# Settling the attention sums of a two-layer macaron block through one block per turn, stored as high and low halves, with the output projection run on from the drain

## The chip, the cores and the metric

One core of a Trainium2 chip runs one program. The metric is the device time of that program in microseconds (us); lower is better. The core has a matrix engine (TensorE, PE in the profile; its weight loads are PEld), a vector engine (DVE), a scalar engine (ACT), GpSimd (POOL), and an engine that here only issues DMAs (SyncE, SP). DMAs run on 16 DMA engines and are ordered only by semaphores.

## The reference, cut to what matters

```python
x = L0_attn_data                                   # (8, 256, 512): 2048 tokens
x = x + 0.5 * _L0_ffn_ref(_layernorm(x), W, bias, A, Bf, coeffs, scales)      # one 512x512 product
x = x + _L0_attn_ref(_layernorm(x), weight, mask)                             # one masked 512x512 product
x = x + 0.5 * _L0_ffn_ref(_layernorm(x), ...)
x = x + 0.5 * _L1_ffn_ref(_layernorm(x), w_gate_up, w_down)                   # silu gate
x = x + _L1_attn_ref(_layernorm(x), ...)
x = x + 0.5 * _L1_ffn_ref(_layernorm(x), w_gate_up, w_down)

def _L1_attn_ref(x, Wq_down, Wq_up, Wq_rope, Wkv_down, Wk_up, Wv_up, Wk_rope, Wo):
    N_HEADS, HEAD_DIM, ROPE = 128, 4, 64           # 8 batches of 256 tokens
    q_c, k_c, v_c = ...                            # (b, s, 128, 4), through a latent of 64
    q_r = (x @ Wq_rope).reshape(b, s, N_HEADS, ROPE)
    k_r = x @ Wk_rope                              # shared by the heads
    scores = (einsum('bqhd,bkhd->bhqk', q_c, k_c) + einsum('bqhd,bkd->bhqk', q_r, k_r)) / sqrt(68)
    out = einsum('bhqk,bkhd->bqhd', softmax(scores), v_c)
    return out.reshape(b, s, 512) @ Wo
```

All is float32. Nearly every product on TensorE is made of three: each operand is split in a high half (float32r) and a low half (the rest), and high x high, low x high and high x low are summed (`split_products`, lines 52 to 56).

## The kernel before, in words

The 2048 tokens are 16 tiles of 128, in 4 groups (`G`) of 4 tiles (`GT`), 512 tokens a group. There are three program blocks with a barrier between them.

**Block A** (lines 573 to 670) runs the three one-product layers and then the first gated feed-forward. Its weights `ffw` come in 22 pieces of 128 x 768 through the two slots of `RAW`; POOL splits each piece into `WH` and `WL` (`split_piece`, lines 542 to 554), the last 6 of them when the products of the linear layers are through, and only then makes the next `inverse_root` (lines 335 to 340), which DVE needs (`offsets`) in chunk 5 of the first group of the feed-forward.

**Block B** (lines 1339 to 1371) first projects queries, keys and values (`project_*`), then walks the attention in 256 units (`UNITS`): a unit is a pair of heads and a group of tokens. A step starts one unit and works on six others in different phases; 8 steps are a turn (`TURN`), 32 turns (`TURNS`) and one turn of drain are written by `steps` (lines 1097 to 1107). In step k SP (`sync_step`) copies the queries of unit k-1, loads keys and queries of unit k from `exk` and `exq` (6 DMAs), stores the row of maxima of unit k-2 and, in odd steps, the sums of two units as 4 DMAs from `OSB` to `att`. PE (`pe_step`) turns the maxima of unit k-2, computes scores for maxima of unit k-1 (line 1210, it waits for the loads of the last step), queries of unit k, P x V of unit k-5 and scores of unit k-3. ACT makes exponentials, POOL their low halves (`PL`, line 1181) and the copy of the values into `VST`, DVE the maxima (line 1310), the copy to `OSB` (line 1321) and the low halves of the queries. Every engine runs its steps strictly in the written order.

P x V leaves four rows for each head and dimension: the parts from the high, middle and low value terms, and the sum of exponentials. **Settling** turns them into the numerator over the denominator, for 4 heads a turn: SP loads 4 blocks from `att` in step 7 (`load_terms`, lines 1037 to 1048), POOL adds in steps 1 and 2 of the next turn and multiplies in step 3, DVE inverts the denominators in step 1 (line 1058), SP stores the quotient to `att_n` in step 6 (`store_quotient`, line 1050). In the drain, DVE splits the raw output weight `Wo` (`split_output_weight`, lines 1024 to 1032), ACT and DVE split the first parts of the output input (`output_high`, `output_low`).

**Block C** (lines 1380 to 1487) settles the last 4 heads, multiplies the attention output with `Wo` (16 parts, group x 128 rows, each split by ACT and DVE after a load of 256 KB through 6 slots), adds it to the residual `X`, reloaded from `x_mid` by 4 DMAs of 1 MB in SP's queue, and runs the second gated feed-forward. 16 of its 22 weight pieces may be split before the output products are done.

Of the kernel before, what the change touches and what calls it, by code (L numbers as in the profile page):

```python
# [33 lines left out]
WOR_AT = 3 * 2048 + G * 2 * GW + G * S  # L34
# [24 lines left out]
def build(nc, x, wT, mwT, maskT, a_er, b_er, coef, scal, bias, ffw, wdown, wqu, wku, wvu, wrope, wo, out):  # L59
    ctx = ExitStack()  # L60
    with ctx:
# [10 lines left out]
        att = nc.dram_tensor("att", (H, OR, TOK), F32).ap()  # L72
        att_n = nc.dram_tensor("att_n", (H, HD, TOK), F32).ap()
# [24 lines left out]
        sbuf(set_a, "gap", [P, D], F32)  # L98
# [45 lines left out]
        VA = sbuf(set_b, "VA", [P, NT, H, VR], BF16)  # L144
# [17 lines left out]
        sbuf(late, "l_skip", [P, WOR_AT], F32)  # L162
        WOR = sbuf(late, "WOR", [P, DC * D], F32)
        sbuf(late, "l_skip2", [P, HH_AT - WOR_AT - DC * D], F32)
        HNUM = sbuf(late, "HNUM", [P, 4, D], F32)
# [376 lines left out]
        def split_piece(pool, s, raw_in, n, piece, flip=0):  # L542
# [26 lines left out]
            "ex_ps", "ex_high", "ex_low", "v_high", "v_rest", "v_mid", "v_low"))  # L569
        x_in = [sem(f"x_in{n}") for n in range(2)]  # L570
        ex_stored = [sem(f"ex_stored{n}") for n in range(4)]

        with nc.Block() as block:
            @block.sync
            def _(sp):
# [3 lines left out]
                sp.wait_ge(sa["raw_read"], len(todo))  # L579
                sp.wait_ge(sa["residual"], FF0)  # L580
# [9 lines left out]
            def _(pool):  # L590
# [13 lines left out]
                for k in range(2 * L0_AT // CW, len(todo)):  # L604
                    split_piece(pool, sa, raw_in, k, todo[k])
                for n in range(LG + 1, LG + G):
                    inverse_root(pool, sa, n)
# [89 lines left out]
        def project_pool(pool):  # L697
# [12 lines left out]
            nc.gpsimd.memset(VST[:, :, :, VR:OR], 1.0).then_inc(m["vst_init"], 1)  # L710
# [6 lines left out]
        def values_low(pool, g):  # L717
            for n in range(GT * g, GT * (g + 1)):
                rest = VREST[:, n % 4, :].rearrange("p (h d) -> p h d", d=HD)
                pool.wait_ge(sp1["v_rest"], n + 1)  # L720
                nc.gpsimd.tensor_scalar(VA[:, n, :, HD:2 * HD], rest, 1.0, 1.0, ALU.mult,
                                        ALU.mult).then_inc(sp1["v_mid"], 1)
                pool.wait_ge(sp1["v_mid"], n + 1)
                nc.gpsimd.tensor_tensor(VA[:, n, :, 2 * HD:VR], rest, VA[:, n, :, HD:2 * HD],
# [15 lines left out]
        def project_dve(dve):  # L740
# [27 lines left out]
            def values_rest(g, t):  # L768
                n = GT * g + t
                dve.wait_ge(sp1["v_high"], n + 1)  # L770
                if n >= 4:
                    dve.wait_ge(sp1["v_low"], n - 3)
                nc.vector.tensor_tensor(VREST[:, t, :].rearrange("p (h d) -> p h d", d=HD),  # L773
                                        ex_bank(NEX + t).rearrange("p (h d) -> p h d", d=HD),
                                        VA[:, n, :, 0:HD], ALU.subtract).then_inc(sp1["v_rest"], 1)

# [52 lines left out]
        def project_act(act):  # L829
# [46 lines left out]
            for g in range(G):  # L876
# [18 lines left out]
                for t in range(GT):  # L895
                    act.wait_ge(sp1["ex_ps"], NOUT * g + NEX + t + 1)
                    nc.scalar.copy(VA[:, GT * g + t, :, 0:HD],
                                   ex_bank(NEX + t).rearrange("p (h d) -> p h d", d=HD)).then_inc(sp1["v_high"], 1)
# [272 lines left out]
        def pool_step(pool, i, k):  # L1171
# [13 lines left out]
            if settled_turn(i):  # L1185
                if k in (1, 2):
                    add_terms(pool, i, k)
                elif k == 3:
                    divide_terms(pool, i)
# [353 lines left out]
```

## Time and profile before

| | |
|---|---|
| median of 3 runs | 2815.87 us (2815.36 to 2816.61) |
| the profiled execution: its own time, its span | 2812.98 us, 2811.2 us |
| granted clock of TensorE, mean | 0.988 of full speed |
| PE busy | 2700.0 us, 96% |
| DVE, ACT, POOL busy | 59%, 58%, 54% |
| block A; block B with the drain; block C | to 563 us; to 2382 us; to the end |

A busy row counts time in which the engine has an instruction in work; matmuls overlap, so a row's mean is longer than the distance between two. In a timeline row the bracket tells how long the engine stood idle before it and which work ended the wait. The chain that ended last is followed back from the end of the run; it names what released each step. 2812.98 - 2811.2 = 1.8 us lie around the span, and the profiled execution is 2.9 us under the median.

### The profile page before, as it was taken

Reading aid. Unit: us, or ns where it says so; the run is one execution under the profiler, and the core shown is the slowest. Engines: PE = TensorE matmul, PEld = TensorE weight load, DVE = VectorE, ACT = ScalarE, POOL = GpSimd, SP = SyncE. Lnnn points to the kernel's source line nnn. Section 1 sums busy time; section 2 is a strip of 40 time slices with the busy share of each in tenths; the row PEclk is TensorE's granted clock in tenths of the full one; section 3 lists DMA queues with packets and bytes.
Section 4 is the critical chain, followed back from the end, with each engine's and each line's share of the span. In section 5 each row is a group of like instructions: output and inputs, shape, how many; then the busy total and the mean of one; then the engine's idle time right before and its main releaser. Section 6 shows DMA issues by size and latency. Waiting matters only on the chain.

```text
span 2811.2 us, 55337 instructions
## 1 busy us (share of the span) xinstructions
PE 2700.0 (96%) x16052; PEld 2113.2 (75%) x16052; DVE 1654.4 (59%) x2829; ACT 1620.5 (58%) x2000; POOL 1528.9 (54%) x1156
## 2 busy tenths in 40 slices
PE   7999999978999999999999999999999997999999
PEld 5878888856777777777777777777777775788887
DVE  7862222276777776777677677777777776422221
ACT  3331222165777777777777777777777776221221
POOL 2450000035777777777778777777777786620000
PEclk9999999989999999999999999999999998999999
DMA  3120000054333333333333333333333334500000
GB/s 131 56 63 13 15 15 15 1 210 131 81 88 88 88 84 84 93 83 84 91 84 84 94 79 88 91 83 85 91 83 87 89 88 112 181 29 15 15 15 15
DMA packets 134713, 212.39 MB, mean 76 GB/s; under 512 B 32513, under 2 KB 71425, under 8 KB 134146
## 3 DMA queue, kind: packets, MB, share of 16 engines
q1 hardware_dynamic: 134658, 211.68, 27.9%
q8 instruction: 31, 0.51, 0.1%
q14 instruction: 24, 0.20, 0.0%
HBM read 97.26 MB, written 46.14 MB: 51 GB/s over the span
## 4 chain that ended last, share of the span: by engine, by line
PE 54%; SPq 10%; issue 6%; DVE 4%; DMA 3%; ACT 2%; POOL 1%; DVEq 0%; ACTq 0%; POOLq 0%
PE psum L54 11%; PE psum L55 11%; PE psum L56 11%; PE psum L1210 8%; PE psum L1270 5%; PE psum L1269 5%; PE psum L1249 3%; SPq L1047 2%; SPq L1168 2%; DMA X<-exq 2%; SPq L1142 1%; DVE MXS L1310 1%; SPq L1137 1%; SPq L1144 1%; SPq L1135 1%
## 5 line engine op out<-in xcount | busy, mean ns | idle before, releaser
L1181 POOL TENSOR_TENSOR PL<-PB,PH 128x1024 f16<-128x1024 f32 x512 | 1087.6, 2144 | 385.5 <-ACT PH L1283 381.4
L1310 DVE TENSOR_REDUCE MXS<-psum 128x2 f32<-128x512 f32 x1024 | 654.6, 679 | 30.1 <-PE psum L1210 30.1
L1283 ACT CAST PH<-PB 128x1024 f16<-128x1024 f32 x512 | 535.8, 1046 | 46.9 <-ACT PB L1280 5.2
L1280 ACT ACTIVATE PB<-psum 128x1024 f32<-128x1024 f32 x512 | 523.0, 1022 | 7.5 <-POOL PL L1181 1.1
L1210 PE MATMUL psum<-K,X 72*128 72x256 f32 x2048 | 383.0, 307 | 27.6 <-DMA X<-exq 22.1
L54 PE MATMUL psum<-XAH,WRH 128*128 128x512 f32 x1024 | 405.5, 396 | 1.7 <-DVE VREST L773 1.4
L1270 PE MATMUL psum<-X,K 128*128 128x512 f32 x1024 | 406.7, 397 | 0.0
L55 PE MATMUL psum<-XAH,WRL 128*128 128x512 f32 x1024 | 405.8, 396 | 0.0
L1269 PE MATMUL psum<-X,K 89*128 89x512 f32 x1024 | 405.6, 396 | 0.0
L56 PE MATMUL psum<-XAL,WRH 128*128 128x512 f32 x1024 | 403.1, 394 | 0.0
L1210 PEld LDWEIGHTS psum<-K,X 72*128 72x128 f32 x2048 | 277.0, 189 | 132.8 <-issue 81.1
L490 ACT ACTIVATE SG<-psum 128x512 f32<-128x512 f32 x88 | 52.6, 598 | 515.3 <-PE psum L56 515.3
L510 DVE TENSOR_TENSOR HF<-psum,SG 128x512 f32<-128x512 f32 x88 | 60.9, 692 | 482.6 <-ACT SG L490 482.6
L1292 ACT CAST X<-psum 64x512 fp32r<-64x512 f32 x256 | 148.8, 581 | 327.0 <-PE psum L56 327.0
L340 POOL TENSOR_TENSOR rstd<-veps,minus_half 128x4 f32<-128x4 f32 x24 | 26.8, 1116 | 557.4 <-DVE veps L327 548.4
L1326 DVE TENSOR_TENSOR X<-psum,X 64x512 fp32r<-64x512 f32 x256 | 174.8, 683 | 250.0 <-ACT X L1292 250.0
L54 PE MATMUL psum<-XTH,WH 128*128 128x512 f32 x704 | 275.1, 391 | 3.2 <-DVE XTL L377 3.2
L55 PE MATMUL psum<-XTH,WL 128*128 128x512 f32 x704 | 275.3, 391 | 0.0
L56 PE MATMUL psum<-XTL,WH 128*128 128x512 f32 x704 | 275.3, 391 | 0.0
L1270 PEld LDWEIGHTS psum<-X,K 128*128 128x128 f32 x1024 | 194.7, 190 | 47.3
L1269 PEld LDWEIGHTS psum<-X,K 89*128 89x128 f32 x1024 | 195.0, 190 | 44.7 <-issue 0.4
L1321 DVE COPY OSB<-psum 128x256 f32<-128x256 f32 x256 | 108.1, 422 | 203.4 <-PE psum L1249 203.4
(134 smaller groups left out, 4275.0 us busy)
## 6 DMA issues: line engine op xcount, KB each, us to landing
X<-X SPq DMA_DIRECT2D x256, 256.0 KB, 2.9
RAW<-in_ffw SPq DMA_DIRECT2D x44, 384.0 KB, 3.1
WRAW<-in_wrope SPq DMA_DIRECT2D x64, 256.0 KB, 3.1
att<-OSB SPq DMA_DIRECT2D x512, 32.0 KB, 1.6
b_xn<-att SPq DMA_DIRECT2D x128, 128.0 KB, 2.4
exq<-X SPq DMA_DIRECT2D x16, 512.0 KB, 4.0
exk<-X SPq DMA_DIRECT2D x16, 512.0 KB, 3.7
K<-exk SPq DMA_DIRECT2D x256, 32.0 KB
```

Of the source, the lines that this page charges most:

```text
L54: nc.tensor.matmul(out, hi_w, hi_x, start=first, stop=False)
L55: nc.tensor.matmul(out, lo_w, hi_x, start=False, stop=False)
L56: return nc.tensor.matmul(out, hi_w, lo_x, start=False, stop=last)
L1181: nc.gpsimd.tensor_tensor(PL[:, k % 2, half_at], PB[:, b, :], PH[:, k % 2, half_at], ALU.subtract).then_inc(m["p_low"], 1)
L1210: last = nc.tensor.matmul(MX[j % 2][:, S * q:S * (q + 1)], X1[0:HI_ROWS, t1, h, S * b + P * q:S * b + P * (q + 1)], K1[0:HI_ROWS, GW * t1 ...
L1269: nc.tensor.matmul(both, K1[0:KROW + 1, ks], X1[0:KROW + 1, t3, :, qs], start=True, stop=False)
L1270: last = nc.tensor.matmul(both, K2[:, ks], X2[:, t3, :, qs], start=False, stop=True)
L1280: nc.scalar.activation(PB[:, b, :], ST[b], ACT.Exp, scale=SC).then_inc(m["exps"], 1)
L1283: nc.scalar.copy(PH[:, slot, 1024 * b:1024 * (b + 1)], PB[:, b, :]).then_inc(m["p_high"], 1)
L1292: nc.scalar.copy(X1[0:ROPE, tg, 0, :], QR[0:ROPE, :]).then_inc(m["q_high1"], 1)
L1310: nc.vector.tensor_reduce(MXS[:, (k - 1) % 2, 2 * j:2 * j + 2], MX[j % 2].rearrange("p (q n) -> p q n", q=2), AXX, ALU.max).then_inc(m["ma ...
L1326: nc.vector.tensor_tensor(X2[0:ROPE, tg, 0, :], QR[0:ROPE, :], X1[0:ROPE, tg, 0, :], ALU.subtract)
```

## The change

1. **Layout.** `att` is stored by chunk of 256 tokens, head, dimension, term, and `VA` and `VST` keep the three value terms of a dimension next to each other, so that the four terms of a row lie side by side. `load_terms` is then one DMA of 512 KB with 4 KB pieces that are 2 MB apart from chunk to chunk, in place of 4 DMAs of 128 KB.
2. **Steps.** The load moves from step 7 to step 6, the two adds from steps 1 and 2 of the next turn to step 7, the inversion from step 1 to step 7, the multiplication from step 3 to step 1. New on POOL: a rounding to the high half in step 1, a subtraction for the low half in step 2. SP stores both halves (256 KB, was 128 KB) in step 3 (was 6).
3. **Wo** is split in block A by POOL in 4 rounds (load 256 KB, two POOL operations, two stores), after the 22 pieces and before the next `inverse_root`, and lies in DRAM as `wo_s`. In the drain its two halves are loaded.
4. **The output stage** follows in the same block, with no barrier. The halves of the attention output are loaded straight into `ot`; ACT and DVE split nothing. PE makes the first three quarters of group 0 in step 3 of the drain, before P x V of the last unit, and of group 1 in step 4 behind it. `X` is reloaded by 4 DMAs that ACT issues after the last P x V. The transposes of the first feed-forward group stand between the products of group 3. The new buffers cover chunks 3 to 10 of `WH`, so 6 pieces, not 16, may be split before the output products end.

```diff
-        att = nc.dram_tensor("att", (H, OR, TOK), F32).ap()
-        att_n = nc.dram_tensor("att_n", (H, HD, TOK), F32).ap()
+        att = nc.dram_tensor("att", (TC, H, HD, NTERM, TS), F32).ap()
+        att_n = nc.dram_tensor("att_n", (2, H * HD, TOK), F32).ap()
+        wo_s = nc.dram_tensor("wo_s", (2, P, DC * D), F32).ap()
...
-        VA = sbuf(set_b, "VA", [P, NT, H, VR], BF16)
+        VA = sbuf(set_b, "VA", [P, NT, H * HD, NV], BF16)
...
+                for c in range(DC):
+                    pool.wait_ge(wos["loaded"], 16 * (c + 1))
+                    nc.gpsimd.tensor_scalar(wo_high[:, :], RAW[:, 0, 0:D], 1.0, 1.0, ALU.mult,
+                                            ALU.mult).then_inc(wos["split"], 1)
+                    pool.wait_ge(wos["split"], 2 * c + 1)
+                    nc.gpsimd.tensor_tensor(RAW[:, 1, 0:D].bitcast(F32R), RAW[:, 0, 0:D], wo_high[:, :],
+                                            ALU.subtract).then_inc(wos["split"], 1)
                 for n in range(LG + 1, LG + G):
                     inverse_root(pool, sa, n)
...
-            for h in range(4):
-                sp.dma_start(terms[32 * h:32 * (h + 1), :, :], att[bass.ds(i * 4 + (h - 4), 1)].rearrange(
-                    "h (e d) (c n) -> (h d c) e n", e=NTERM, c=TC)).then_inc(o["terms_in"], 16)
+            sp.dma_start(terms[:, :, :],
+                         att[:, bass.ds(i * 4 - 4, 4)].rearrange("c h d e n -> (h d) c (e n)")
+                         ).then_inc(o["terms_in"], 16)
...
+        def store_settled(sp, i):
+            sp.wait_ge(o["quotients"], i * 3 - 3)
+            sp.dma_start(att_n[:, bass.ds(i * 16 - 32, 16), :].rearrange("e q (c n) -> (q c) e n", c=TC),
+                         terms[:, 1:3, :]).then_inc(o["settled"], 16)
...
+            nc.gpsimd.tensor_scalar(terms[:, 1, :].bitcast(F32R), terms[:, 0, :], 1.0, 1.0, ALU.mult,
+                                    ALU.mult).then_inc(o["quotients"], 1)
+
+        def low_terms(pool, i):
+            pool.wait_ge(o["quotients"], i * 3 - 4)
+            nc.gpsimd.tensor_tensor(terms[:, 2, :].bitcast(F32R), terms[:, 0, :], terms[:, 1, :].bitcast(F32R),
+                                    ALU.subtract).then_inc(o["quotients"], 1)
...
+            if tail(i, k, 1):
                 sp.wait_ge(m["q_ps"], UNITS)
-                sp.dma_start(WOR[:, :], wo).then_inc(o["wo_in"], 16)
...
+                for e in range(2):
+                    sp.dma_start(WO[e][:, :].bitcast(F32), wo_s[e]).then_inc(o["wo_in"], 16)
+                sp.wait_ge(o["settled"], 16 * (AHEAD * 32 // 4))
+                for g in range(2):
+                    load_ot(sp, g, 0, AHEAD, ot_in[g])
+            if k == 3 and from_turn(i, 2):
+                store_settled(sp, i)
+            if k == 6 and from_turn(i, 1):
                 load_terms(sp, i)
...
+            if k == 1 and from_turn(i, 2):
+                divide_terms(pool, i)
+            if k == 2 and from_turn(i, 2):
+                low_terms(pool, i)
+            if k == 7 and from_turn(i, 1):
+                add_terms(pool, i)
...
+            if tail(i, k, 3):
+                out_early(pe, 0)
+            if tail(i, k, 4):
+                out_early(pe, 1)
...
+            for k, piece in enumerate(ctodo):
+                if k == 4:
+                    inverse_root(pool, sc, 0)
+                if k == 6:
+                    pool.wait_ge(sc["products"], NT)
+                split_piece(pool, sc, craw_in, k, piece)
...
+                    if g == G - 1 and t >= 2:
+                        pe.wait_ge(sc["residual"], GT * (g - 1) + GT)
+                        transpose(pe, sc, t - 2, t - 2, XN[:, t % 2, :], None)
...
+            act.wait_ge(m["pv"], UNITS)
+            for g in range(G):
+                act.dma_start(X[:, GT * g:GT * (g + 1), :], x_mid[GT * g:GT * (g + 1)].rearrange("t p d -> p t d")
+                              ).then_inc(cx_in[g], 16)
```

## Rows read from the trace of the kernel before

**Rows 1.** The page: busy time and share of the span by engine

```profile
PE 2700.0 (96%) x16052; PEld 2113.2 (75%) x16052; DVE 1654.4 (59%) x2829; ACT 1620.5 (58%) x2000; POOL 1528.9 (54%) x1156
```

**Rows 2.** PE's timeline, steps 1, 2 and 3 of a turn: start, us, work, wait before

```profile
1506.03 0.27 PE L1227 MATMUL psum<-ident,MXS 128*8 128x128 f32 x1
1507.03 0.73 PE L1210 MATMUL psum<-K,X 72*128 72x256 f32 x4 [0.72 <-DMA X<-exq]
...
1513.47 0.27 PE L1227 MATMUL psum<-ident,MXS 128*8 128x128 f32 x1
...
1515.92 0.29 PE L1249 MATMUL psum<-PH,VST 128*32 128x256 f16 x4 [0.31 <-DVE NM L1305]
...
1520.61 0.27 PE L1227 MATMUL psum<-ident,MXS 128*8 128x128 f32 x1
...
1527.07 0.27 PE L1227 MATMUL psum<-ident,MXS 128*8 128x128 f32 x1
```

**Rows 3.** The chain that ended last, its loads of queries: first and last of 29

```profile
757.34 1.57 DMA X<-exq
...
2252.64 1.73 DMA X<-exq
```

**Rows 4.** SP's timeline, steps 3, 4, 6, 7 of that turn, and the drain

```profile
1523.64 0.70 SPq L1148 DMA_DIRECT2D X<-NM  x1
...
1530.24 0.28 SPq L1144 DMA_DIRECT2D X<-exq  x1
...
1543.88 0.40 SPq L1053 DMA_DIRECT2D att_n<-b_xn  x1
...
1550.52 1.92 SPq L1047 DMA_DIRECT2D b_xn<-att  x4
1552.71 1.86 SPq L1168 DMA_DIRECT2D att<-OSB  x4
...
2357.85 0.67 SPq L1148 DMA_DIRECT2D X<-NM  x1
```

**Rows 5.** DVE's timeline, the inversion of step 1

```profile
1513.72 1.74 DVE L1058 RECIPROCAL b_xn<-b_xn 128x256 f32<-128x256 f32 x1
```

**Rows 6.** POOL's timeline, the second add, after the low halves of step 2

```profile
1519.46 0.73 POOL L1065 TENSOR_TENSOR b_xn<-b_xn 128x256 f32<-128x256 f32 x1
```

**Rows 7.** PE's timeline from the drain to the second feed-forward

```profile
2368.68 0.29 PE L1249 MATMUL psum<-PH,VST 128*32 128x256 f16 x4 [0.97 <-POOL PL L1181]
...
2377.51 0.40 PE L1249 MATMUL psum<-PH,VST 128*32 128x256 f16 x4 [8.21 <-DVE OSB L1321]
...
2412.73 0.80 PE L54 MATMUL psum<-WH,XTH 128*128 128x512 f32 x1 [3.50 <-DVE X L1466]
...
2433.73 0.39 PE L56 MATMUL psum<-WL,WH 128*128 128x512 f32 x1
...
2439.19 0.53 PE L54 MATMUL psum<-XTH,WH 128*128 128x512 f32 x1 [1.40 <-DVE XTL L377]
```

**Rows 8.** Busy time by stretches of 5 us, then PEclk, DMA share, GB/s

```profile
2375.00:2380.00 5.00, 1.04 (x16) 0.52 (x16) 4.47 (x8) 0.00 (x0) 0.42 (x1) 0.50 0.00 0
...
2400.00:2405.00 5.00, 5.00 (x24) 4.14 (x23) 1.39 (x2) 0.81 (x2) 0.00 (x0) 1.00 1.03 391
```

**Rows 9.** The chain that ended last, its DMAs after the last P x V

```profile
2384.63 3.34 DMA b_xn<-att
...
2390.91 3.87 DMA att_n<-b_xn
...
2398.39 12.31 DMA HNUM<-att_n
```

**Rows 10.** POOL's timeline, block A, first group of the feed-forward

```profile
234.34 1.42 POOL L340 TENSOR_TENSOR rstd<-veps,minus_half 128x4 f32<-128x4 f32 x1 [26.16 <-DVE veps L327]
```

**Rows 11.** DVE's timeline, the same group, chunk 5

```profile
239.23 0.15 DVE L332 SCALAR_TENSOR_TENSOR nbias<-mv,rstd 128x4 f32<-128x4 f32 x1
```

**Rows 12.** Groups of instructions: the low half of a weight piece | busy, mean ns

```profile
L550 POOL TENSOR_TENSOR WL<-RAW,WH 128x768 fp32r<-128x768 f32 x44 | 84.6, 1922 | 3.7
```

More of the change, by code:

```diff
@@ L33 @@
 WD_AT = HH_AT + 2 * GW
-WOR_AT = 3 * 2048 + G * 2 * GW + G * S
+OUT_AT = RAW_AT + 2 * D + CW + 3 * CW
+OUT2_AT = OUT_AT + NI * CW
 TC = 8
@@ L569, in build @@
             "ex_ps", "ex_high", "ex_low", "v_high", "v_rest", "v_mid", "v_low"))
+        wos = dict((n, sem("wo_" + n)) for n in ("loaded", "split", "stored"))
         x_in = [sem(f"x_in{n}") for n in range(2)]
@@ L1034, in settled_turn, with load_ot @@
-        def settled_turn(i):
-            return not isinstance(i, int) or i >= 2
+        o = dict((n, sem("o_" + n)) for n in ("terms_in", "recip", "sums", "quotients", "settled", "wo_in"))
+        ot_in = [sem(f"o_ot_in{g}") for g in range(G)]
+        def load_ot(sp, g, c0, c1, signal):
+            for e in range(2):
+                sp.dma_start(ot[g][e][:, c0:c1, :].bitcast(F32), att_n[e, P * c0:P * c1, GW * g:GW * (g + 1)].rearrange(
+                    "(c p) n -> p c n", p=P)).then_inc(signal, 16)
@@ L1037, in load_terms, with from_turn @@
+        def from_turn(i, first):
+            return not isinstance(i, int) or first <= i <= TURNS
         def load_terms(sp, i):
@@ new lines, in out_dve, with add_projection @@
+        def out_dve(dve):
+            def add_projection(g, t):
+                if t == 0:
+                    dve.wait_ge(cx_in[g], 16)
+                dve.wait_ge(sc["products"], GT * g + t + 1)
+                nc.vector.tensor_tensor(xtile(GT * g + t), out_bank(g, t), xtile(GT * g + t),
+                                        ALU.add).then_inc(sc["residual"], 1)
+            dve.sem_inc(sc["low"], NT)
+            for g in range(2):
+                for t in range(GT):
+                    add_projection(g, t)
+            dve.wait_ge(sc["residual"], GT)
+            moments(dve, sc, 0, [X[:, t, :] for t in range(GT)])
+            offsets(dve, sc, 0)
+            for g in range(2, G):
+                for t in range(GT):
+                    add_projection(g, t)
+            for t in range(GT):
+                low_half(dve, sc, NT + t, t, xt(XTL, t), xt(XTH, t))
+            with dve.Fori(0, G - 1) as g:
+                ffn_dve(dve, sc, g * GT + NT, g, g * GT + GT, g + 1, g * GT, g * GT + GT, True, g * GT + 2 * GT)
+            ffn_dve(dve, sc, 2 * NT - GT, G - 1, 0, 0, NT - GT, 0, False, 0)
```

310 lines of the change are left out of this document (113 added, 197 removed).

## The prediction

> **What bounds the kernel now.** The page's first part comes first: PE is busy for 96% of the span [rows 1], so an edit can only give what PE idles, and the question is where that is. The next view is PE's own timeline over one turn of the attention loop. Each step begins with the turning of the maxima, so the distance of those rows is the length of a step: 1506.03 to 1513.47 is 7.44 us, 1513.47 to 1520.61 is 7.14, 1520.61 to 1527.07 is 6.46 [rows 2]. 6.46 us is the undisturbed step, filled with matmuls from end to end; two of the eight steps of a turn are longer. In the first, step 1, PE stands 0.72 us for a load of queries; the step is 0.98 us too long. In the second, step 2, P x V waits 0.31 us for the row of maxima that DVE makes, and the step is 0.68 us too long. The chain that ended last shows the load of queries as a link once a turn, 29 times from 757.34 to 2252.64 [rows 3]: (2252.64 - 757.34) / 28 = 53.40 us a turn, against 8 x 6.46 = 51.68. A turn loses 1.72 us, of which 0.68 is step 2 and 1.04, in the mean, the load.
>
> Whose fault the load is, SP's timeline tells. In step 7 SP issues the 4 settling loads, 1.92 us from 1550.52, and right behind them the 4 stores of sums, 1.86 us from 1552.71 [rows 4]; the loads of step 0 stand behind both. In step 3 only the stores are there, the last load of step 4 is issued at 1530.24, and with the 1.57 us that such a load takes to land [rows 3] it is there at 1531.8, while PE asks at about 1533.6: 1.8 us of cover. Whose fault step 2 is, DVE's timeline tells: the inversion, 1.74 us, at the end of step 1 [rows 5].
>
> The other idle stretch is the drain with the output stage, from the third-last P x V to the second feed-forward, read from PE's timeline [rows 7]. P x V of the last unit waits 8.21 us for DVE, which splits Wo; the barrier comes after it; then products run; PE stands again before 2412.73, behind a load of 256 KB that took 12.31 us [rows 9]; the products end at 2434.1 and the feed-forward begins at 2439.19.
>
> **The loop, part by part.** *Settling load* to step 6, one DMA. It takes the slot where the store of the quotient stood, at 1543.88 [rows 4], between stores of sums that have landed and step 7 with its own; nothing of settling is left in step 7. Step 0 then looks like step 4, which does not stall: the load's 1.04 us a turn go, 29 x 1.04 = 30.2, and some 0.3 in the last turn, which has a smaller one. **-30.5 us.** What is late next: PE itself. The data are needed by POOL and DVE at the end of step 7, some 9 us after the issue; landing took 3.3 us for the last of 4 DMAs [rows 9], so 5 us of cover. Three times that landing time would use it up.
>
> *Store of both halves* to step 3. It is a wait and an issue in front of the sums' stores, with the loads of step 4 behind it. The wait: the low half is made by POOL at the end of step 2, where the second add stands now, until 1520.19 [rows 6]; SP comes by after its row of maxima, at 1524.34 [rows 4]. 4.1 us of cover. The issue: 0.40 us [rows 4], against the 1.8 us of step 4. Nothing, and 1.4 us are left.
>
> *POOL's operations*: two adds in step 7, product and rounding in step 1, subtraction in step 2, none longer than 0.73 us [rows 6]. At most 1.5 us a step, and POOL is busy 54% of the time [rows 1]; its low halves of step k are read more than 2 us later. Nothing. The new stride in the copy to `VST` has no row; between nothing and double the work it stays in the same idle time. Nothing.
>
> *Inversion* to step 7: the same 1.74 us in the same place of a step [rows 5]. Step 0 instead of step 2 is 0.68 us too long. No change. Bounds: the turn's whole 0.68 gone (-20 us in 30 turns), which nothing in the row speaks for, and doubled by POOL's adds beside it (+20); I take the row at its word.
>
> **Block A.** Wo's split goes into POOL's idle 26.16 us before the next root at 234.34 [rows 10]; POOL is free from 208.2 (234.34 - 26.16). A round is a load (some 3 us to land), two POOL operations (2 us by the weight pieces, whose low half of 768 columns takes 1.9 us [rows 12], less for 512), and two stores (some 3 us with their issue). Four rounds without the last stores are 29 us: POOL ends at 237 and has the root at 238.5. DVE asks at 239.23 [rows 11], and behind DVE PE has another chunk's first products of 24 x 0.23 = 5.6 us. **0 us**, up to +3 if a round takes 10 us. The projections see a memset more of a fraction of a microsecond: 0 to +0.5.
>
> **The drain and output stage.** All in the times of the trace of before. *Loads.* SP has issued the row of maxima of step 1 of the drain by 2358.5 [rows 4] and then queues 2 x 1 MB of Wo, 2 x 0.75 MB for group 0, 2 x 0.75 MB for group 1. At the 391 GB/s of the busiest stretch [rows 8], Wo and group 0 (3.67 MB) need 9.4 us plus some 2 to land: 2370. Group 1 lands at 2374.
> *Early products.* P x V of the last unit but one is at 2368.68 [rows 7]. Then 27 products of group 0 wait for 2370 and hold up P x V of the last unit. 87 products from 2412.73 to 2433.73, the first 7 at the lower clock, give 0.227 us each at full clock ((2433.73 - 2415.78) / 79). The clock granted in the drain is 0.50 [rows 8], and nothing raises it before the products begin; at about 0.43 us for the first 14 and 0.23 for the rest, they take 9 us: 2379. So the last P x V is at 2379, not 2377.51: +1.5. DVE's split, which held it, is gone, and early products stand in its place. Bounds: full clock throughout (2376.3) and a late load (2382).
> *Chain to the last quarter.* From there: copy and stores 2.2 us, landing 2, load of 512 KB 4.5, adds beside the inversion 1.8, product, rounding and subtraction 2.3, store 4 (3.87 [rows 9], now twice the bytes), load of the last quarter 3.8, about 21 us: 2400.9. PE fills 10.5 us of it with 45 products and idles 10. The barrier is not in it, ACT's and DVE's splitting neither.
> *Rest.* 24 products for the last quarters with some at the lower clock, 7.6 us; 96 for groups 2 and 3, 22.3 us with two transposes: 2431.4, before 2434.1. Their loads, 5.2 MB, take 13.5 us at 391 GB/s from 2397, so they are in time. Behind the last product two transposes are left, not four: 3.5 us to the feed-forward, was 5.1. It begins at 2434.9 rather than 2439.2: **-4.3 us**. Bounds -9 and +10, as the chain comes out.
>
> *ACT's reload of X*, 4.2 MB in 10.8 us, runs beside the chain. In SP's own queue a DMA stood behind three such loads for 12.31 us [rows 9]; no row shows a DMA of ACT. I take half the bandwidth for the chain's DMAs, 2 to 3 us in the landing times above; standing wholly behind it would be up to 10.8. The Trainium skill (DMA: Bandwidth & Descriptors, "Queues, rings and completion order") has each DMA engine go round-robin between the queues of SP and ACT, packet by packet, which gives the first; a single first-in-first-out order would make the stage come out some 8 us later.
>
> *Second feed-forward.* 16 pieces after the last product instead of 6. A piece is some 3.1 us (0.9 + 1.9 [rows 12] and its load): a chunk of two pieces 6.2 us against PE's 36 x 0.23 = 8.4. 16 pieces are 50 us; the next root is then ready 51 us after the last product, DVE asks in chunk 5, 3.5 + 46 = 50 us after it, and PE has 5 us of other work. 0, up to +2.
>
> **Sum.** -30.5 + 0 - 4.3 = -34.8 on 2812.98 gives 2778.2; with the median 2.9 us over that execution, **2781 us**.
>
> **The rivals.** (a) *The output stage loses.* A DMA wait takes the barrier's place: the early products late, or the chain behind X's reload. For it: twice the bytes, and the 12.31 us. Against: 391 GB/s are there. +8 to +10 instead of -4.3: 2795; anything between is 2789 to 2800. Chance 0.22. (b) *The stall only moves.* Settling has as much to do as before; the extra DMA volume or POOL's adds bring back about 1 us a turn, elsewhere. Against: the covers of 1.4, 4.1 and 5 us. 2812 to 2816, within 0.2%. Chance 0.04. (c) *SP is held in step 3*, slower. SP issues in order; if the low half comes after 1524.34 + 1.4 = 1525.7, the loads of step 4 are late. A POOL running one step behind has it at about 1527.3: 1.6 us a turn, 30 turns, +48 for the lost cover, less 35: about 2829. It decides from 5.5 us of delay. Against: the add in that very place ends at 1520.19 [rows 6]. Chance 0.04. (d) *More*: the inversion finds room in step 0, or the drain runs at full clock: 2760 to 2772. Chance 0.06.
>
> **How the numbers follow.** The forecast, 2772 to 2789, has 0.64; (a) 0.22; (b) 0.04; (c) 0.04; (d) 0.06. The range 2772 to 2796 takes in the forecast and most of (a), with the bounds of block A. Faster by over 0.2% (5.6 us, about what a measurement can tell from no change) are forecast, (a) and (d): 0.92. Within: 0.04. Slower: 0.04.
>
> **What would show it.** Turns of 52.4 us; no idle time of PE for a load of queries; one step of 7.1 us in a turn, now step 0. The first early products at about 9.4 us after SP's loads are queued, the last P x V behind them, PE idle some 10 us before the last quarters, the feed-forward 4 us nearer to the last full step. A turn of 53 us or more, a wait of POOL's root in block A (a root later than 239.2), or a feed-forward that begins more than 80 us after the row of maxima of step 1 of the drain (now 2439.19 - 2357.85 = 81.3; forecast 77) would make the sum wrong.

## The result and the profile after

The changed kernel takes 2797.43 us (median of 4 runs, 2793.32 to 2798.68); the kernel before, beside it, 2815.61 us. The ratio is 0.9933 [0.9921, 0.9945]: faster by 18.2 us, about half of the 34.8 us forecast, and 1.4 us above the upper end of the range, a miss smaller than the 5.4 us between the fastest and the slowest of its own four runs. The profiled execution took 2798.68 us, its span 2796.9 us at a granted clock of 0.984; that is 14.3 us less span than before, and the comparison of the traces below is made against these 14.3 us.

Busy time by engine, which answers to [rows 1]:

```profile
PE 2699.3 (97%) x16052; PEld 2118.1 (76%) x16052; DVE 1634.1 (58%) x2805; ACT 1617.1 (58%) x1984; POOL 1577.6 (56%) x1228
```

PE does the same work in the same time; what changed is idle time. **The loop** came out as forecast. PE's timeline, steps 7, 0 and 1 around a turn's border (start, us, work, wait before), answers to [rows 2]:

```profile
1538.79 0.27 PE L1245 MATMUL psum<-ident,MXS 128*8 128x128 f32 x1
...
1545.26 0.27 PE L1245 MATMUL psum<-ident,MXS 128*8 128x128 f32 x1
1547.61 0.29 PE L1267 MATMUL psum<-PH,VST 128*32 128x256 f16 x4 [0.22 <-DVE NM L1324]
1552.40 0.27 PE L1245 MATMUL psum<-ident,MXS 128*8 128x128 f32 x1
1558.86 0.27 PE L1245 MATMUL psum<-ident,MXS 128*8 128x128 f32 x1
```

1545.26 to 1552.40 is the one step of 7.14 us, now step 0; all others are 6.46, and no product waits for a load of queries any more. From the opening row of the first full turn with settling, 759.76, to that of the drain, 2330.77 (below), 30 turns take 1571.0 us, 52.37 a turn (before, from 752.16 to 2353.07, 1600.9 us, 53.36 a turn). SP's timeline, steps 3 and 6, answers to [rows 4]:

```profile
1516.84 0.44 SPq L1038 DMA_DIRECT2D att_n<-b_xn  x1
...
1536.39 0.65 SPq L1031 DMA_DIRECT2D b_xn<-att  x1
```

Both halves are stored with no wait of SP in step 3, and the settling load costs SP 0.65 us in step 6 where step 7 had 1.92.

**Block A.** POOL's timeline, first and last round of Wo and the root, which answers to [rows 10]:

```profile
216.33 0.62 POOL L623 TENSOR_SCALAR wo_high<-RAW 128x512 fp32r<-128x512 f32 x1 [3.06 <-DMA RAW<-in_wo]
...
241.64 0.62 POOL L623 TENSOR_SCALAR wo_high<-RAW 128x512 fp32r<-128x512 f32 x1 [6.39 <-DMA RAW<-in_wo]
242.34 1.29 POOL L626 TENSOR_TENSOR RAW<-RAW,wo_high 128x512 fp32r<-128x512 f32 x1
243.60 1.01 POOL L346 TENSOR_TENSOR rstd<-veps,minus_half 128x4 f32<-128x4 f32 x1
```

A round takes (241.64 - 216.33) / 3 = 8.4 us. The root begins at 243.60 and is ready at 244.61, later than the 239.2 that the prediction had named as a sign of being wrong, and DVE does wait for it [rows 11]:

```profile
244.65 0.16 DVE L338 SCALAR_TENSOR_TENSOR nbias<-mv,rstd 128x4 f32<-128x4 f32 x1 [2.15 <-POOL rstd L346]
...
249.97 0.69 DVE L516 TENSOR_TENSOR HF<-psum,SG 128x512 f32<-128x512 f32 x1 [4.53 <-ACT SG L496]
```

The chunk products on DVE's timeline are at 241.81 and 249.97, 8.16 us apart, as far as in the kernel before (238.62 to 246.78): DVE had over 4 us of idle time behind, so the wait costs nothing.

**The projections** cost 4.4 us in this pair of traces. Groups of instructions, shapes apart (busy, mean ns of one | idle before, releaser):

```profile
L743 POOL TENSOR_SCALAR VA<-VREST 128x512 bf16<-128x512 f32 x16 | 16.9, 1059 | 41.1 <-DVE VREST L795 41.1
L918 ACT CAST VA<-psum 128x512 bf16<-128x512 f32 x16 | 14.5, 1069 | 0.0
```

In the kernel before the same two groups had a mean of 620 and 605 ns. The first exponentials come at 683.11 instead of 675.51: 7.6 us later, of which 3.2 were there before block B began. One pair is a rough measure here. From block B's first statistics to the row that opens the first step, the seven traces with this layout (this one and six below) take 102.7 to 105.9 us, and the seven that write runs of four take 97.2 to 99.2: no overlap, and 6.1 us apart in the mean.

**The drain and the output stage** lost what the forecast had them win. In the drain no unit starts any more, so its steps grow emptier. PE's timeline in the kernel before, the two rows that open steps 0 and 1 of the drain:

```profile
2353.07 0.27 PE L1227 MATMUL psum<-ident,MXS 128*8 128x128 f32 x1
2357.24 0.27 PE L1227 MATMUL psum<-ident,MXS 128*8 128x128 f32 x1
```

From 2353.07 to the second feed-forward at 2439.19 [rows 7] are 86.1 us. The same in the changed kernel:

```profile
2330.77 0.27 PE L1245 MATMUL psum<-ident,MXS 128*8 128x128 f32 x1
2333.21 0.41 PE L1267 MATMUL psum<-PH,VST 128*32 128x256 f16 x4 [1.70 <-DVE NM L1324]
...
2338.62 0.41 PE L1245 MATMUL psum<-ident,MXS 128*8 128x128 f32 x1
...
2353.10 0.77 PE L55 MATMUL psum<-WO,OT 128*128 128x512 f32 x1 [3.32 <-issue]
...
2361.26 0.29 PE L1267 MATMUL psum<-PH,VST 128*32 128x256 f16 x4
...
2390.21 0.80 PE L55 MATMUL psum<-WO,OT 128*128 128x512 f32 x1 [17.90 <-DMA OT<-att_n]
...
2424.85 0.50 PE L55 MATMUL psum<-XTH,WH 128*128 128x512 f32 x1 [1.40 <-DVE XTL L383]
```

2330.77 to 2424.85 are 94.1 us. The barrier and the 8.21 us wait for DVE's split are gone; in their place stands one wait of 17.90 us for the last quarter of the attention output. The chain that ended last says what it is made of, and answers to [rows 9]:

```profile
2364.71 5.67 DMA att<-OSB
2370.45 8.07 DMA b_xn<-att
2378.55 1.76 DVE b_xn L1043
...
2382.62 2.17 DMA att_n<-b_xn
```

Busy time by stretches of 5 us (PE, PEld, DVE, ACT, POOL, then PEclk, DMA share, GB/s), which answers to [rows 8]; the first lies in the early loads, the others in the chain:

```profile
2345.00:2350.00 5.00, 2.46 (x23) 1.19 (x21) 0.00 (x0) 4.51 (x5) 5.00 (x4) 1.00 0.97 367
...
2370.00:2375.00 5.00, 2.31 (x11) 1.57 (x9) 0.00 (x0) 0.00 (x0) 0.00 (x0) 1.00 1.05 401
...
2380.00:2385.00 5.00, 0.00 (x0) 0.00 (x0) 0.30 (x1) 0.00 (x0) 4.28 (x6) 0.50 0.15 52
```

While the 32 KB stores and the 512 KB load of the chain are under way the DMA engines run full; the bytes are mostly those of ACT's reload of `X`, issued from 2361.94 on. From its first product to the end, the second feed-forward takes 372.0 us in both.

The sum: +3.2 at the start, +4.4 projections, -29.9 loop (1600.9 less 1571.0), +8.0 drain and output: -14.3. The +3.2 is not the change's. Block B's first statistics are at 562.90 in the kernel before and 566.08 after, and in the twelve runs below, whose first block is that of one or the other, anywhere from 563.61 to 567.04; the two that run the old block A are at 563.79 and 567.04. In the pair of profiles 2.1 us of it are there by 50 us (the same instruction of DVE is at 49.91 and at 47.83), where PE's products between 36 and 39 us run at 0.43 us each and not at 0.23. So a span alone tells parts of this kernel to 3 us; the distances within a trace, used below as "drain" (from the row that opens its step 0 to the second feed-forward), tell them better. Three traces of the old drain, those of the kernel before and of the fifth and ninth runs, have 86.1 to 86.7 us; two of the new one, this and the third run, have 94.1 and 94.2.

### The profile page after: what moved, and what is told of

It reads as the page before. It is cut to its first block, busy times and chain, and to the rows that moved or that the text cites. A ratio compares the mean times of both kernels' runs of the same rounds, so it can differ in the third digit from the quotient of the medians.

```text
span 2796.9 us, 55183 instructions
## 1 busy us (share of the span) xinstructions
PE 2699.3 (97%) x16052; PEld 2118.1 (76%) x16052; DVE 1634.1 (58%) x2805; ACT 1617.1 (58%) x1984; POOL 1577.6 (56%) x1228
## 3 DMA queue, kind: packets, MB, share of 16 engines
q1 hardware_dynamic: 126674, 220.07, 29.9%
## 4 chain that ended last, share of the span: by engine, by line
PE 68%; DVE 4%; issue 3%; ACT 2%; DMA 2%; POOL 1%; DVEq 0%; SPq 0%; ACTq 0%; POOLq 0%
PE psum L55 13%; PE psum L56 13%; PE psum L57 13%; PE psum L1228 10%; PE psum L1288 7%; PE psum L1287 7%; PE psum L1267 4%; DVE MXS L1329 1%; PE psum L1245 1%; DVE X L1345 1%; ACT X L1314 1%; DMA XTL<-att_n 0%; DVE X L1347 0%; DMA exq<-X 0%; ACT VA L918 0%
```

## The experiments

All times are medians; the kernel before, beside each, was between 2815.0 and 2815.9 us. The runs are numbered in the order in which they stand here; the numbers are used below.

**Which of the waits in the output stage?** The first pair takes one suspect away each. *First run: P x V of the last unit ahead of the early products of group 0,* which go behind it in step 4:

```diff
-            if tail(i, k, 3):
+            if tail(i, k, 4):
                 out_early(pe, 0)
-            if tail(i, k, 4):
                 out_early(pe, 1)
```

> The changed kernel with one edit: in the drain PE makes the early output products of group 0 only behind P x V of the last unit. Theory (early products hold the last P x V, and the chain behind it sets the start of the feed-forward): the last P x V comes about 24 us after the last full step's end instead of 30.5, all of the settling chain moves with it, and the run is 6 to 7 us shorter than the changed kernel, about 2791. Rival (the chain waits for transfers that are queued at a fixed time, so nothing is won by starting it earlier): under 2 us.

Measured 2796.36 us (0.9928 [0.9912, 0.9945]), drain 92.5. The last P x V comes 27.8 us into the drain (30.5 in the changed kernel), not 24. Little came of it, by a wait that neither theory had. PE's timeline and the chain that ended last:

```profile
2357.74 0.40 PE L1267 MATMUL psum<-PH,VST 128*32 128x256 f16 x4 [8.87 <-DVE OSB L1339]
```

```profile
2347.98 9.10 DMA att<-OSB
```

A 32 KB store of sums, which takes 1.67 us in the drain of the old order (the fifth run below), took 9.10 us: it stands in SP's queue behind the 5.2 MB of Wo and of groups 0 and 1. `OSB` comes free only then, so DVE's copy is late, and PE with it. In the changed kernel this sat hidden behind the early products.

*Second run: the reload of `X` held until the settling load has landed:*

```diff
             act.wait_ge(m["pv"], UNITS)
+            act.wait_ge(o["terms_in"], 16 * TURNS)
```

> The changed kernel with one edit: ACT issues the reload of X only when the last settling load has landed. Theory (the reload's 4 MB, on ACT's queue, slow the stores of sums, 5.67 us to land, and the settling load, 8.07 us): the stores land in about 1.7 to 2 us, the load in about 3.5 to 4.5, the feed-forward begins 7 to 8 us earlier, about 2790. Rival (the settling load is slow because its 4 KB pieces are 2 MB apart): the load stays at 7 to 8 us and only the stores get faster, about 4 us won.

Measured 2793.92 us (0.9923 [0.9906, 0.9939]), drain 91.9. The chain that ended last:

```profile
2363.51 1.69 DMA att<-OSB
2365.28 4.70 DMA b_xn<-att
...
2374.08 6.77 DMA att_n<-b_xn
```

Store and load fall from 5.67 and 8.07 to 1.69 and 4.70: 7.4 us that ACT's reload cost them. The reload then falls on the store of the quotient, 6.77 us where it had been 2.17, so 4.6 come back. Holding the second queue's reload moves most of its delay to another transfer; the drain is 2.2 us shorter.

**Third run, the layout alone:** `VA` as before, three runs of four values, and only the copy to `VST` reordering them:

```diff
-        VA = sbuf(set_b, "VA", [P, NT, H * HD, NV], BF16)
+        VA = sbuf(set_b, "VA", [P, NT, H, VR], BF16)
...
-                nc.gpsimd.tensor_scalar(VA[:, n, :, 1], rest, 1.0, 1.0, ALU.mult,
+                nc.gpsimd.tensor_scalar(VA[:, n, :, HD:2 * HD], rest, 1.0, 1.0, ALU.mult,
...
-                    VA[:, GT * t2:GT * (t2 + 1), bass.ds(pair * 8, 8), :].rearrange("p t (h d) e -> p t h d e", h=2)
+                    VA[:, GT * t2:GT * (t2 + 1), bass.ds(pair * 2, 2), :].rearrange("p t h (e d) -> p t h d e", e=NV)
```

> The changed kernel with VA kept as in the kernel before, in runs of four values a term, and the copy into VST reading it with the stride instead. Theory (writes of single 2-byte values with gaps cost ACT 1069 ns for 605 and POOL 1059 for 620, on the projections' path): both fall back to about 0.6 us, the projections are 4.4 us shorter, about 2793. The copy into VST, now reading with a stride, may cost more than 266 ns; up to 0.8 us it stays under PE's steps. Rival (the projections are longer for another reason, as the longer memset or a later weight load): under 1 us won.

Measured 2790.76 us (0.9912 [0.9896, 0.9929]), 6.7 less than the changed kernel; the drain, 94.2, is the same, the row that opens it is 5.6 us earlier, of which 1.3 was there at block B's first statistics (564.76), so 4.3 are the projections (the median fell by 6.7, nearer to the 6.1 between the seven traces and seven above). Groups, shapes apart:

```profile
L743 POOL TENSOR_SCALAR VA<-VREST 128x512 bf16<-128x512 f32 x16 | 9.9, 619 | 41.2 <-DVE VREST L795 41.2
L919 ACT CAST VA<-psum 128x512 bf16<-128x512 f32 x16 | 8.6, 605 | 0.8 <-PE psum L959 0.7
L1168 POOL COPY VST<-VA 128x96 bf16 x232 | 62.0, 267 | 0.0
```

The writes are back at 619 and 605 ns. The copy now reads values that lie four apart, where in the changed kernel it reads `VA` without gaps; both write `VST` in runs of three with a gap of one. It takes 267 ns, 266 in the changed kernel and 260 before, so neither gap costs anything there.

**Fourth run, the 7.14 us step:** the inversion in two halves of 128 columns, in steps 7 and 0:

```diff
-            nc.vector.reciprocal(terms[:, NV, :], terms[:, NV, :]).then_inc(o["recip"], 1)
+            part = terms[:, NV, P * n:P * (n + 1)]
+            nc.vector.reciprocal(part, part).then_inc(o["recip"], 1)
...
-                invert_terms(dve, i)
+                invert_terms(dve, i, 0)
+            if k == 0 and from_turn(i, 2):
+                invert_terms(dve, i, 1)
```

> The changed kernel with the inversion of a turn in two halves of 128 columns, one at the end of step 7 and one at the end of step 0. Theory (0.68 us of step 0 is lost because 1.74 us of inversion do not fit into DVE's slack there, of about 1.3 us before P x V and 1 us before the next maxima): 0.9 us each fit, a turn takes 51.7 us instead of 52.37, about 20 us in all, 2777. Rival (any DVE work there delays PE in proportion): the loss is split, 0.3 us in each of two steps, nothing won.

Measured 2774.87 us (0.9858 [0.9841, 0.9874]), 22.6 less than the changed kernel. DVE's timeline, and PE's rows that open steps 6, 7 and 0:

```profile
1534.97 0.94 DVE L1045 RECIPROCAL b_xn<-b_xn 128x128 f32<-128x128 f32 x1
1541.43 0.94 DVE L1045 RECIPROCAL b_xn<-b_xn 128x128 f32<-128x128 f32 x1
```

```profile
1528.26 0.27 PE L1247 MATMUL psum<-ident,MXS 128*8 128x128 f32 x1
1534.72 0.27 PE L1247 MATMUL psum<-ident,MXS 128*8 128x128 f32 x1
1541.18 0.27 PE L1247 MATMUL psum<-ident,MXS 128*8 128x128 f32 x1
```

All steps are 6.46 us. 0.94 us in front of the row of maxima is hidden and 1.74 is not; 30 turns take 1550.4 us for 1571.0, 20.6 less (30 x 0.68 = 20.4); the rest is the drain (91.3), whose step 0 now has half an inversion ahead of it and takes 4.95 us for 7.85.

**Fifth run, the loop's gain without the rest:** the kernel before, with its store of the quotient in step 4 and its 4-DMA settling load in step 6:

```diff
-            if k == 6 and settled_turn(i):
+            if k == 4 and settled_turn(i):
                 store_quotient(sp, i)
-            if k == 7 and (not isinstance(i, int) or 1 <= i < TURNS):
+            if k == 6 and (not isinstance(i, int) or 1 <= i < TURNS):
                 load_terms(sp, i)
```

> The kernel before with two lines moved: the quotient is stored in step 4 instead of 6 and the settling load, still 4 DMAs, issued in step 6 instead of 7. Theory (PE's wait for queries comes from where SP issues the settling load, in front of step 7's stores and step 0's loads, and not from the number of its DMAs or from the layout): a turn takes 52.4 us, the wait for queries is gone, the run is about 30 us shorter than before, 2785. Rival (the one DMA with 4 KB pieces is what helps): 1.9 us of issue in step 6 delay step 7 as they did step 0, and less than a third is won.

Measured 2784.54 us (0.9892 [0.9876, 0.9909]): 31 us faster than before, and 12.9 faster than the whole change. 30 turns take 1571.2 us, as in the changed kernel; the drain stays as it was, 86.7 us. Its stores are the measure for the ones above:

```profile
2351.99 1.67 DMA att<-OSB
2355.28 3.19 DMA b_xn<-att
...
2361.41 3.31 DMA att_n<-b_xn
```

So two step numbers give the loop's whole gain; the layout with one DMA, the moved arithmetic and the early Wo add nothing to it. Which of the two numbers is needed, or both, no run separates.

**Sixth run, SP's small stores ahead of the early loads,** on the first run's order: the block that loads `WO` and groups 0 and 1 moves behind the stores of sums of step 1.

```diff
-            if tail(i, k, 1):
-                sp.wait_ge(m["q_ps"], UNITS)
-                for e in range(2):
-                    sp.dma_start(WO[e][:, :].bitcast(F32), wo_s[e]).then_inc(o["wo_in"], 16)
...
+            if tail(i, k, 1):
+                sp.wait_ge(m["q_ps"], UNITS)
+                for e in range(2):
+                    sp.dma_start(WO[e][:, :].bitcast(F32), wo_s[e]).then_inc(o["wo_in"], 16)
...
```

> The changed kernel with two edits in the drain: the early products of group 0 behind the last P x V, and SP's stores of sums of step 1 ahead of its 5.2 MB of early loads. Theory (with the first edit alone the last P x V waited 8.87 us because DVE's copy waited for those stores, which took 9.10 us behind the loads in SP's queue): the stores land in 2 us, the last P x V comes right behind POOL's last low half, about 23 us after the turn of the maxima that opens the drain, not 30.5, and the feed-forward begins 3 to 6 us earlier than in the changed kernel, about 2793. Rival (the stage is bound by its 14.6 MB of transfers, which start at the same time as before): under 1.5 us.

Measured 2791.05 us (0.9916 [0.99, 0.9933]), drain 86.5. The last P x V comes 22.9 us into the drain (2353.67; 30.5 in the changed kernel) and its wait for `OSB` is gone. With the queue's order mended the new stage is level with the old one, not better: behind the last P x V stand `att<-OSB` 5.22 and `b_xn<-att` 8.73, and a wait of 9.26 us for the last quarter. The load stands beside ACT's reload again; for the store there is a second suspect, SP's own early loads, which the next run tells apart.

**Seventh run, the reload in two held halves,** on top of that:

```diff
+            act.wait_ge(o["terms_in"], 16 * TURNS)
             for g in range(G):
+                if g == 2:
+                    act.wait_ge(ot_in[1], 64)
```

> The kernel of e6_stores_first, with X reloaded in two parts: half when the last settling load has landed, half when the last quarters of the output input have. Theory (the chain's own transfers no longer share the DMA engines with 4 MB): stores 1.7 us, load 4.7, store of both halves under 4 where it was 6.8 with X held in one part, last quarters sooner; 6 to 10 us less than the changed kernel, about 2789. Rival (volume): X comes later instead and the products of groups 2 and 3 wait for it; as e6.

Measured 2792.61 us (0.9918 [0.9902, 0.9935]), drain 87.1: nothing won. The settling load is down to 4.62. The stores of sums are not down to the 1.7 us expected, though no byte of the reload moves before they have landed: with P x V this early, they stand in SP's queue behind what is left of its early loads. Two more things are late: the store of the quotient, 5.58, and a load that had not been on the chain at all:

```profile
2359.34 4.16 DMA att<-OSB
...
2385.32 17.91 DMA RAW<-in_ffw
```

The last row is a pair of feed-forward pieces queued behind the loads of groups 2 and 3. POOL splits them ahead of the root that the feed-forward needs.

**Eighth run, everything together:** the seventh run (which holds the first and the sixth) with the runs of four of the third and the halves of the fourth.

```diff
-        VA = sbuf(set_b, "VA", [P, NT, H * HD, NV], BF16)
+        VA = sbuf(set_b, "VA", [P, NT, H, VR], BF16)
...
-                invert_terms(dve, i)
+                invert_terms(dve, i, 0)
+            if k == 0 and from_turn(i, 2):
+                invert_terms(dve, i, 1)
...
```

> The changed kernel with what the first four runs showed, together: the inversion in halves, VA in runs of four, and the drain of e7_x_staged. If the parts add: 22 + 7 + 6 to 8 us less than the changed kernel, 2760 to 2763.

Measured 2761.4 us (0.981 [0.9793, 0.9826]), drain 83.7: 54 us faster than before.

**Ninth run, the old stage with the new loop:** the fifth run, with the inversion in halves in steps 1 and 2.

```diff
-            if k == 1 and settled_turn(i):
-                invert_terms(dve, i)
+            if k in (1, 2) and settled_turn(i):
+                invert_terms(dve, i, k - 1)
```

> The kernel before with the settling load in step 6, the quotient stored in step 4, and the inversion in halves in steps 1 and 2; layout, projections, drain and output stage as before. Theory (all that the change won lies in the loop, and its output stage and value layout cost 8 and 4 us): 2784.5 less 20 to 22, 2763, within a few us of the mended change. Rival (part of the loop's gain hangs on the one-block layout once the inversion no longer covers it): turns over 52 us, 2770 or more.

Measured 2763.58 us (0.9813 [0.98, 0.9826]), drain 86.2. It takes all but 2 of the 54 us, with the barrier, DVE's split of Wo and 4 DMAs a settling load in place.

**Tenth and eleventh run, two more placings of the reload.** Not held, against the eighth run:

```diff
-            act.wait_ge(o["terms_in"], 16 * TURNS)
             for g in range(G):
-                if g == 2:
-                    act.wait_ge(ot_in[1], 64)
```

> The changed kernel with the inversion in halves, VA in runs of four, and the drain of e6_stores_first (X reloaded at once, by ACT). In e7 and e8 the chain to the feed-forward went over a weight piece that took 17.9 us to land behind the held half of X; here it should not. Theory: the feed-forward begins 2 to 3 us sooner than in e8, 2758 to 2759. Rival (holding X back is neutral, the clock of the run made the difference): as e8, 2761.

and 1 MB at once, 3 MB when the settling load has landed, also written against the eighth run:

```diff
-            act.wait_ge(o["terms_in"], 16 * TURNS)
             for g in range(G):
-                if g == 2:
-                    act.wait_ge(ot_in[1], 64)
+                if g == 1:
+                    act.wait_ge(o["terms_in"], 16 * TURNS)
```

> As e10, with only the first quarter of X reloaded at the last P x V and the other three when the last settling load has landed. Theory (the stores and the settling load share the engines with 1 MB in place of 4): stores under 4 us, load 5 to 6 us, chain 3 us shorter, 2756 to 2757, unless the three quarters then stand in the way of the output input: then as e10.

Measured 2761.47 (0.981 [0.9796, 0.9823]) and 2763.8 us (0.9816 [0.9803, 0.983]), drains 84.7 and 87.5. The first missed the 2758 to 2759 expected, the second the 2756 to 2757: its stores took 5.29 us with 1 MB beside them (under 4 expected), its load 6.29, and the store of the quotient 6.98. Three placings of the same 4.2 MB lie within 2.4 us of each other, and the intervals can't order them. With the DMA engines full in this stretch, a placing moves the delay among the store, the load, the quotient and the pieces. That holds for these placings, it is not shown that none is better.

**Twelfth run, the first 8 us of the drain.** In the changed kernel its step 0 has no queries to make, and it takes 7.85 us where it took 4.17. One inversion moved, that of the last turn, from the end of step 7 to step 1 of the drain:

```diff
-            if k == 7 and from_turn(i, 1):
+            if k == 7 and from_turn(i, 1) and not (isinstance(i, int) and i == TURNS - 1):
                 invert_terms(dve, i)
+            if tail(i, k, 1):
+                invert_terms(dve, TURNS - 1)
```

> The changed kernel, with one edit: the inversion that ran at the end of step 7 of the last turn, ahead of the emptied step 0 of the drain, runs in step 1 of the drain. In the changed kernel that emptied step takes 7.85 us to the next (4.17 before the change), its products wait 1.70 us for the matrix that the inversion hands over, and the granted clock falls there, 9 us earlier in the drain than before the change. Theory, that this inversion causes both: step 0 lasts 4.2 us, SP queues its early loads of Wo some 5.5 us after that step begins and not 9.3, the last product of probabilities and values comes 3 us sooner, and the run is some 3 us shorter. Rival, that transfers set the chain behind it in any case, or that the inversion costs the same in step 1: under 1 us.

Measured 2795.47 us (0.993 [0.9914, 0.9947]), drain 88.7. PE's timeline, steps 0 and 1 of the drain:

```profile
2332.62 0.27 PE L1245 MATMUL psum<-ident,MXS 128*8 128x128 f32 x1
2333.41 0.29 PE L1267 MATMUL psum<-PH,VST 128*32 128x256 f16 x4
...
2336.79 0.27 PE L1245 MATMUL psum<-ident,MXS 128*8 128x128 f32 x1
```

Windows of the changed kernel, and then of this run, over the same stretch:

```profile
2335.00:2340.00 5.00, 4.54 (x23) 3.11 (x26) 1.57 (x3) 2.75 (x3) 2.60 (x3) 0.50 0.00 0
```

```profile
2335.00:2340.00 5.00, 3.39 (x29) 2.36 (x29) 1.99 (x5) 4.48 (x6) 4.97 (x4) 0.98 0.18 32
```

Step 0 is 4.17 us again; the wait of 1.70 us is gone, and the granted clock, 0.50 of full (1.2 GHz) in the changed kernel after that wait, stays at 0.98. It falls later: from 2340.6 on it is 0.50 here too. The other traces say how firm the link is. In all six with the wait of 1.70 us the clock is down to 0.50 within step 0, which takes 7.30 to 7.85 us. In the four with the inversion in halves ahead of the new drain the wait is 0.90 us: the fourth and eighth runs keep full clock (a step of 4.95 us), the tenth and eleventh fall to 0.50 (6.09 and 6.20). In the four without such a wait it stays at 1.00 through step 0. So the wait was followed by the low clock each time when it was long, and twice in four when it was short. SP queues the early loads 5.5 us into the drain (2338.12), and not 9.3. Within the trace the drain is 5.4 us shorter, as the theory has it and more; the medians differ by 2.0 us only. This run's first statistics are at 566.04 as in the changed kernel's profile, and the row that opens its drain 1.9 us later. Those 1.9 us are all there at the row that opens the first step (671.06 against 669.20): they lie in the projections, whose code is the same, within the spread of the seven traces given above.

## Why the prediction was right, and where it was not

**Bound and method: right.** PE idles where the text put it, and the loop's term, the largest, was worked out to 0.6 us: 30.5 forecast, 29.9 measured. The three covers held (no wait of SP in step 3, none of POOL or DVE for the settling load), and rivals (b) and (c) have no row after. The inversion's row was rightly taken at its word: the 0.68 us stay, now in step 0. The fourth run adds what the step left unasked: the 0.68 us belongs to the length of one DVE instruction ahead of the row of maxima, and half the length is free. The second feed-forward, forecast at 0 up to +2, took the same 372.0 us.

**Block A: right in effect, off in a size.** The root was ready at 244.6 instead of 238.5. Of these 6.1 us, 3.2 are the late start of this trace, 1.3 the three rounds of 8.4 us where the text's parts (3 + 2 + 3) give 8, and the rest a later first round. The cost stayed 0, within the bound of +3, because of DVE's idle time that the forecast did not count; its sign of being wrong, a root later than 239.2, was set too tight.

**Projections: the step failed.** "The projections see a memset more ...: 0 to +0.5" left out that the new layout changes how three terms are written: 128 x 512 values one by one with a gap of two, where all rows of before write runs of four. That went 605 to 1069 ns on ACT and 620 to 1059 on POOL, 4.4 us in this pair (6.1 in the mean of seven traces a side), undone in the third run. Of the three terms only the low one, a subtraction on POOL, hardly moved (1280 to 1294 ns). The forecast had asked about the new stride only in the loop's copy to `VST`, where it is free. The Trainium skill (SBUF — State Buffer, "Door 1: The DMA port swizzle") has a stride cost nothing within a 16-byte line, 8 bf16 values. For a read the traces agree: DVE's subtraction in the projections reads `VA` with a step of 3 values, 6 bytes, and takes 690 ns for 681. The same step costs the copies that write it 1.7 to 1.8 times the time, so for such writes the measurement decides.

**Drain and output stage: the step failed,** by 12.3 us (-4.3 forecast, +8.0 measured); rival (a) came true, with its size, and so did a sign of being wrong: the feed-forward begins 86.2 us after the row of maxima of step 1 of the drain, above the 80 named. Counted from the row that opens the drain:

| us | forecast | measured | off |
|---|---|---|---|
| early loads queued | 5.4 | 9.3 | +3.9 |
| from there to the first early product | 11.5 | 13.0 | +1.5 |
| early products until the last P x V | 9.0 | 8.2 | -0.8 |
| last P x V to the last quarter's first product | 21.9 | 28.9 | +7.0 |
| from there to the feed-forward | 34.0 | 34.6 | +0.6 |

(Forecast: 2358.5, 2370, 2379, 2400.9 and 2434.9 less 2353.07.) The sum is +12.2. Three sentences of the text failed. "Inversion to step 7 ... No change" was true for the loop but not where step 0 is empty: there the same 1.74 us stop PE for 1.70 us and the granted clock then falls to 0.50; the twelfth run takes back 5.4 us. "Chain ... about 21 us" rested on "I take half the bandwidth ..., 2 to 3 us in the landing times": 32 KB of stores took 5.67 us where they take 1.67, and 512 KB took 8.07 where they take 4.7, together +7.4 by the second run. (The seven terms of that sum also make 20.6 us, not the 21.9 between 2379 and 2400.9; the store of both halves, put at 4, took 2.17 and paid for that.) The Trainium skill's rule (DMA: Bandwidth & Descriptors, "Queues, rings and completion order") that engines go round-robin between the queues, packet by packet, is not spoken against by this: the chain's DMAs did not stand wholly behind the 10.8 us of the reload. But half the bandwidth is not what a small DMA got beside it: the store took 3.4 times as long. And "the last P x V is at 2379: +1.5" gave the early products' place a price only for the products; that 5.2 MB also stand in front of SP's small stores, the first run showed (9.10 us), and the sixth, with both mended, brings the drain from 94.1 to 86.5.

The forecast had PE idle for 10 us ahead of the last quarters. It was 17.90, since a later chain only lengthens this wait.

## What to carry to other kernels

Read a stall in a step-ordered loop by asking which queue the late transfer stands in, and try the step numbers alone before the rebuild: here two of them gave 31 us, and a rebuild around them gave 18. Where a barrier and a split are merged away, write out the chain of transfers behind the last producer, with what each queue, the other queue too, has in front of or beside it at that moment; small stores belong ahead of megabytes. Where a layout changes, price its writers as well as its readers, and where an instruction that was hidden in a full step moves ahead of an emptied one, price that one occurrence by itself.

## What the runs showed of the hardware

- Writing 512 bf16 values a partition with a step of three took 1069 ns on ACT (605 in runs of four) and 1059 on POOL (620); a subtraction on POOL with the same output went only from 1280 to 1294 ns. Reading with that step cost DVE 690 ns for 681, and a small copy on POOL (128 x 96) took 266 to 267 ns against 260 when it wrote runs of three with a gap of one, also with a read step of four.
- 32 KB stores on SP's queue: 1.67 us alone, 5.2 to 5.7 beside 4.2 MB on ACT's queue with SP's own loads done, 4.16 and 2.91 (seventh and eighth runs) behind the end of SP's own loads with nothing on ACT's queue, 9.10 behind 5.2 MB on their own.
- 512 KB in pieces of 4 KB, 2 MB apart from chunk to chunk, took 4.62 to 4.70 us in one DMA with little beside it, and 7.9 to 9.2 beside the reload.
- A wait of PE of 1.70 us in a thin step was followed by a granted clock of 0.50 in six traces of six, one of 0.90 us in two of four; in four without it the step kept full clock.
